# Local attention in another order, expert weight halves made earlier, the last expert's second layer in plain fp32, the gate's marks on VectorE

## The chip, the cores and the metric

The kernel runs on the 8 cores of one Trainium2 chip. Each core takes one image of the batch of eight; the weights are the same for all. The cores exchange nothing. The time of a run is in device microseconds (us) and is that of the slowest core. A core has TensorE (PE), VectorE (DVE), ScalarE (ACT), GpSimd (POOL), SyncE (SP), which here only issues DMAs, and 16 DMA engines. Everything is float32; fp32r is a float32 that TensorE multiplies in one pass.

## The reference

x is (8, 128, 16, 16): 128 channels and 256 pixels per image.

```python
x = x + conv(_gn(x))                  # linear attention over 3x3 depthwise q, k, v; silu; 1x1 out
t = to_tokens(x)                      # (8, 256, 128)
t = t + attn(ln(t))                   # 16 window tokens and 240 feature tokens
t = t + moe(ln(t))

# attn: 8 heads of 16
aw = softmax(Qw . [Kw, chunk of Kf])  # each window token over itself and its 15 features
out_wtok = aw @ [Vw, chunk of Vf]
scores = Qf . [out_wtok of the chunk, 17 neighbours of Kf]
w_wtok = softmax over the chunk of scores[0]
w_fea  = softmax over the 17 of scores[1:]
out_fea = w_wtok * out_wtok + w_fea @ 17 neighbours of Vf

# moe: 8 experts, F = 512, top 2 of the softmax
comb = sum of the two highest softmax(xf @ gate_W + gate_b), at their experts
out  = sum over e of comb[:, e] * (gelu(xf @ W1[e] + b1[e]) @ W2[e] + b2[e])
```

## The kernel before

The kernel is written by hand as one instruction stream for each engine, with semaphores between them; each engine works through its stream in order. Channels lie on the 128 partitions, the 256 pixels along the free axis.

Stages. The convolution block makes `X1` and its normalised form `hn` (L992). The attention block follows: products of `hn` with `q_w`, `k_w` and `av_w` (L528 to L533), `qw` and `qwin` for the window queries (L995, L998), the window scores (L537), whose softmax is `pw` (L771, L1010, L1012), turned and multiplied with `avn` (L565), which gives `owm` and `outw` (L1047, L1051). Beside it runs the local attention in two halves of the 15 blocks of queries: `score_blocks` into the PSUM banks of `SCORE_BANK` (32x32 products, L545), then on DVE `local_max`, `local_shift`, `local_sum`, `local_reciprocal`, `local_divide`, with `local_exp` on ACT between them, all in the SBUF tile `sl`; `turn` on TensorE and `copy_local` on ACT make `plT`, and `local_outputs` (L584) multiplies it with `vw`. `local_heads` on DVE and its counterpart on ACT (L800) copy each block's own heads into `att_local`. A third softmax, over each chunk's scores `ws` (L575, L1064 to L1070, `wn`), gives `att` (L1082). `att` and the two `att_local` go through `wout_c` (L602 to L606), squares and mean (L804, L608) and the reciprocal root (L703, L705) to `hs`, the experts' input. `keep_clock` issues products of zeros on TensorE while it would stand idle; nothing reads them.

Experts. Each fp32 factor is split into a high and a low fp32r half, and a product is three passes: high x high, low weight x high, high weight x low (`PASSES`). The 16 weight tensors (expert e, layer 0 or 1, number 2e + layer) are split early: `high_weights` copies on ACT (L712), `low_weights` subtracts on POOL (L874). For expert e, `hidden(e)` makes 4 tiles of 128 hidden units (L615, 12 passes), ACT applies Gelu into `hid` (L817) and, for tiles 2 and 3 of all experts but 0, a second time into the high half (L819). DVE makes the high half of tiles 0 and 1 (`high_tiles`, L1102) and the low halves (`low_tiles`, L1111), in the pieces that `high_pieces` and `low_pieces` list. `output(e)` adds the 12 passes of the second layer (L639). TensorE's order is hidden(3), output(2), hidden(4), output(3) and so on to hidden(7), output(6), output(7).

Gate. Its product is at L666. DVE, ACT and POOL then work out the two marks (`gate_hot`), the odds and `gate_comb` in steps counted by the semaphore `gate_step`. TensorE turns `gate_comb` (L680), DVE copies it to `combT` (L1162), SP writes it to DRAM and reads it back spread over all partitions, two experts at a time (`share`, L402 to L406). `weigh(e)` on DVE (L1118) waits for its share rows and for `output(e)`, and multiplies; the first is queued in the middle of expert 4's `low_tiles`. POOL adds the products of experts 0 to 5 to `X2` (L912), DVE those of 6 and 7 (L1179), and SP stores `X2`.

Queues around the change: on ACT the copies of weight halves stand between the activations at fixed places, and on POOL low halves 6 to 13 stand behind `att_window` (L883) and ahead of the gate's steps.

## Time and profile before

| | |
|---|---|
| time, median of 3 runs (lowest, highest) | 79.8 us (79.19, 80.17) |
| time of the profiled execution | 79.22 us |
| its span on the slowest core (core 6); the fastest (core 3) | 77.5 us; 74.0 us |
| busy: PE, DVE | 67.0 us (86%), 47.7 us (62%) |
| busy: ACT, POOL | 45.7 us (59%), 39.0 us (50%) |
| chain that ended last, by engine | PE 66%, DVE 17%, ACT 5%, issue 4%, POOL 4% |
| granted TensorE clock, mean: core 6; the other cores | 0.934; 0.968 to 0.977 |

A row of a timeline gives the start in us from the beginning of the span, the duration in us, the engine, the line of the kernel, the operation, output<-inputs, the shape and the count; in square brackets stand the idle time of the engine ahead of it and what ended it. Rows that overlap on one engine do so because its instructions are pipelined. The granted clock is a share of full speed, 1.00 being 2.4 GHz and 0.50 being 1.2 GHz. A wait counts only where the chain passes through it.

### The profile page before, as it was taken

Reading aid. Unit: us, or ns where it says so; the run is one execution under the profiler, and the core shown is the slowest. Engines: PE = TensorE matmul, PEld = TensorE weight load, DVE = VectorE, ACT = ScalarE, POOL = GpSimd, SP = SyncE. Lnnn points to the kernel's source line nnn. Section 1 sums busy time; section 2 is a strip of 40 time slices with the busy share of each in tenths; the row PEclk is TensorE's granted clock in tenths of the full one; section 3 lists DMA queues with packets and bytes.
Section 4 is the critical chain, followed back from the end, with each engine's and each line's share of the span. In section 5 each row is a group of like instructions: output and inputs, shape, how many; then the busy total and the mean of one; then the engine's idle time right before and its main releaser. Section 6 shows DMA issues by size and latency. Waiting matters only on the chain.

```text
span 77.5 us, 1773 instructions; the slowest of 8 cores (74.0 to 77.5 us)
## 1 busy us (share of the span) xinstructions
PE 67.0 (86%) x647; PEld 60.1 (77%) x647; DVE 47.7 (62%) x123; ACT 45.7 (59%) x108; POOL 39.0 (50%) x53
## 2 busy tenths in 40 slices
PE   4999999999987999799725889999899999999530
PEld 4999969999944788699625478999699999897520
DVE  4822229976412243599796007497777699999960
ACT  3204157935757856569690158688939997967000
POOL 6833804999920053006999980007700639948100
PEclk9999999999999955999995556999999999999999
DMA  0998999999700000000000000000001950000001
GB/s 4 260 175 260 284 300 274 310 325 340 263 19 0 4 0 4 0 8 0 0 8 0 0 0 0 0 0 8 0 4 63 278 200 8 0 4 0 0 0 68
DMA packets 2780, 6.73 MB, mean 87 GB/s; under 512 B 450, under 2 KB 979, under 8 KB 2772
## 3 DMA queue, kind: packets, MB, share of 16 engines
q1 hardware_dynamic: 2336, 6.07, 24.9%
q10 hardware_dynamic: 436, 0.55, 3.1%
q8 instruction: 5, 0.08, 0.4%
q14 instruction: 3, 0.02, 0.1%
HBM read 6.48 MB, written 0.14 MB: 85 GB/s over the span
## 4 chain that ended last, share of the span: by engine, by line
PE 66%; DVE 17%; ACT 5%; issue 4%; POOL 4%; DVEq 0%
PE bank L465 11%; PE bank L639 10%; PE bank L615 9%; PE bank L431 7%; DVE hid_split_lo L1111 4%; DVE prod_y L1118 2%; PE bank L419 2%; ACT L749 2%; DVE att L1082 2%; PE bank L608 2%; PE bank L602 2%; PE bank L500 1%; PE bank L451 1%; PE bank L455 1%; PE bank L559 1%
## 5 line engine op out<-in xcount | busy, mean ns | idle before, releaser
L874 POOL TENSOR_TENSOR w_split_lo<-expert,w_split_hi 128x512 fp32r<-128x512 f32 x16 | 20.7, 1322 | 11.2 <-ACT w_split_hi L712 11.2
L817 ACT ACTIVATE hid<-bank,expert 128x256 f32<-128x256 f32 x32 | 13.5, 477 | 3.8 <-PE bank L615 3.8
L1111 DVE TENSOR_TENSOR hid_split_lo<-hid,hid_split_hi 128x512 fp32r<-128x512 f32 (+1 forms) x19 | 12.5, 672 | 0.5 <-ACT hid_split_hi L819 0.3
L639 PE MATMUL bank<-hid_split_hi,w_split_hi 128*128 128x256 f32 x32 | 9.4, 294 | 1.1 <-DVE hid_split_lo L1111 1.1
L712 ACT ACTIVATE w_split_hi<-expert 128x512 fp32r<-128x512 f32 x16 | 9.6, 625 | 0.0
L639 PE MATMUL bank<-hid_split_lo,w_split_hi 128*128 128x256 f32 x32 | 9.1, 285 | 0.0
L615 PE MATMUL bank<-hs_split_hi,w_split_hi 128*128 128x256 f32 x32 | 9.1, 288 | 0.0
L639 PE MATMUL bank<-hid_split_hi,w_split_lo 128*128 128x256 f32 x32 | 8.9, 279 | 0.0
L615 PE MATMUL bank<-hs_split_hi,w_split_lo 128*128 128x256 f32 x32 | 8.8, 279 | 0.0
L615 PE MATMUL bank<-hs_split_lo,w_split_hi 128*128 128x256 f32 x32 | 8.6, 279 | 0.0
L639 PEld LDWEIGHTS bank<-hid_split_hi,w_split_hi 128*128 128x128 f32 x32 | 6.0, 187 | 1.7 <-issue 1.4
L819 ACT ACTIVATE hid_split_hi<-bank,expert 128x256 fp32r<-128x256 f32 x14 | 6.8, 489 | 0.0
L1102 DVE CAST hid_split_hi<-hid 128x512 fp32r<-128x512 f32 (+1 forms) x11 | 5.4, 495 | 1.8 <-ACT hid L817 1.8
L431 PE MATMUL bank<-idle 128*128 128x128 f32 x22 | 5.5, 428 | 1.1 <-DVE idle L918 1.1
L912 POOL TENSOR_TENSOR X<-X,prod_y 128x256 f32<-128x256 f32 x6 | 5.5, 917 | 1.6 <-DVE prod_y L1118 1.0
L431 PEld LDWEIGHTS bank<-idle 128*128 128x128 f32 x22 | 5.1, 332 | 1.3 <-DVE idle L918 1.1
L639 PEld LDWEIGHTS bank<-hid_split_lo,w_split_hi 128*128 128x128 f32 x32 | 6.0, 188 | 0.1
L615 PEld LDWEIGHTS bank<-hs_split_hi,w_split_hi 128*128 128x128 f32 x32 | 6.0, 188 | 0.1
L615 PEld LDWEIGHTS bank<-hs_split_hi,w_split_lo 128*128 128x128 f32 x32 | 6.0, 188 | 0.0
L639 PEld LDWEIGHTS bank<-hid_split_hi,w_split_lo 128*128 128x128 f32 x32 | 6.0, 188 | 0.0
L615 PEld LDWEIGHTS bank<-hs_split_lo,w_split_hi 128*128 128x128 f32 x32 | 5.9, 188 | 0.0
L465 PEld LDWEIGHTS bank<-q_diag,q_cols 128*128 128x128 f32 x36 | 4.1, 192 | 0.4 <-DVE q_cols L944 0.4
(225 smaller groups left out, 142.9 us busy)
## 6 DMA issues: line engine op xcount, KB each, us to landing
expert<-in_expert SPq DMA_DIRECT2D x8, 514.5 KB, 12.3
share<-comb_rows SPq DMA_DIRECT2D x4, 256.0 KB, 3.9
con<-in_const ACTq DMA_DIRECT2D x1, 398.0 KB, 6.1
attn_w<-in_attn SPq DMA_DIRECT2D x1, 324.0 KB, 7.1
conv_w<-in_conv SPq DMA_DIRECT2D x1, 199.0 KB, 5.1
taps_w<-in_taps ACTq DMA_DIRECT2D x1, 137.0 KB, 2.9
X<-in_x SPq DMA_DIRECT2D x1, 128.0 KB, 2.7
out<-X SPq DMA_DIRECT2D x1, 128.0 KB, 1.7
```

Source lines behind the costliest of these rows:

```text
L419: t = transpose(dst[:, k * C:(k + 1) * C], tile(src, first + k), ident[:, :])
L431: mm(bank[i][:, 0:C], idle[:, :], idle[:, :], start=True, stop=True)
L465: t = mm(bank[i][:, n * C:(n + 1) * C], token_tile(cols, side, y, n), tile(diag, side * SIDES + y), start=(side == 0 and y == 0 and n == 0 ...
L615: return mm(P[f], tile(w_split[e][0][a], f), hs_split[b][:, :], start=(a, b) == PASSES[0], stop=(a, b) == PASSES[-1])
L639: t = mm(P[FT + e % Y_BANKS], tile(w_split[e][1][a], f), hid_split[e % 2][b][:, f * PIX:(f + 1) * PIX], start=(f == 0 and (a, b) == PASSES ...
L712: S(w_split[e][layer][0][:, :], raw_weight(e, layer), ACT.Copy).then_inc(w_hi, 1)
L817: S(hid[e % 2][:, pixel], P[f], ACT.Gelu, bias=b1(e, f)).then_inc(gelu_done, 1)
L819: S(hid_split[e % 2][0][:, pixel], P[f], ACT.Gelu, bias=b1(e, f)).then_inc(gelu_hi, 1)
L874: G.tensor_tensor(w_split[e][layer][1][:, :], raw_weight(e, layer), w_split[e][layer][0][:, :].bitcast(F32), ALU.subtract).then_inc(w_read ...
L912: G.tensor_tensor(X2[:, :], X2[:, :], prod_y[e % Y_BANKS][:, :], ALU.add).then_inc(added, 1)
L1102: V.tensor_copy(hid_split[e % 2][0][:, part], hid[e % 2][:, part]).then_inc(hid_hi, 1)
L1111: V.tensor_tensor(low, hid[e % 2][:, part], high.bitcast(F32), ALU.subtract).then_inc(hid_lo, 1)
```

## The change

It does the following.
- Attention: k is projected before q; the window scores are multiplied before the band mask is laid into bank 3; `qwin` is made by one `scalar_tensor_tensor` from PSUM. The window softmax keeps its exponentials in PSUM (`P[2]`), and the first local half does the same (`local_exps`). `local_divide(1)` moves behind the shift of `ws`. The second local half is turned after `local_outputs(0)`, and half of the `vw` products (`window_values`) move ahead of the turn of `pw`. On ACT the `hwin` copies go ahead of `qpar`, `avn` behind the exponential of `pw`, and the exponential of `wn` ahead of the second `plT` copy.
- `keep_clock` issues products of 128 columns instead of 64, 3 instead of 5 at its first place, and two each at three new places instead of two behind `same_head`.
- ACT's high weight halves move earlier: 1 to 5, 6, 7 and 8 stand within the convolution block, 9 and 10 behind the second reciprocal root, 11 and 12 behind `avn`, 13 behind the first `plT` copy, 14 in expert 3. POOL's low halves 0 to 9 stand ahead of `aq`, 10 to 12 ahead of `att_window`, 13 behind it, 14 behind the gate. Half 15 is not made at all.
- Last expert: its second layer is 4 plain fp32 products of the raw weight with `hid`. ACT's second Gelus and DVE's high and low halves for expert 7 go.
- Gate: `gate_hot`'s sum of ranks moves from POOL to DVE; the two POOL steps on the odds have a semaphore of their own (`gate_odds`); the transpose stands behind `output(1)` instead of ahead of its last tile.

The diff is cut to its core; the semaphores' declarations and renumbered counts of `gate_step` are left out.

```diff
             singles = [(f, f + 1) for f in range(FT)]
-            return {0: singles, NE - 1: [(0, FT // 2)] + singles[FT // 2:]}.get(e, [(0, FT // 2), (FT // 2, FT)])
+            return singles if e == 0 else [(0, FT // 2), (FT // 2, FT)]
...
             return local(sl[:, first * KB:last * KB])
+        def local_exps(half):
+            return local_weights(half) if half else local_scores(half)
...
                 for _ in range(count):
-                    mm(bank[i][:, 0:C // 2], idle[:, :], idle[:, 0:C // 2], start=free, stop=free)
+                    mm(bank[i][:, 0:C], idle[:, :], idle[:, :], start=free, stop=free)
...
             mm(bank[6][:, 0:NW], q_w, hn[:, 0:NW], start=True, stop=True).then_inc(qw_proj, 1)
+            mm(P[1], k_w, hn[:, :], start=True, stop=True).then_inc(k_proj, 1)
             mm(P[0], q_w, hn[:, :], start=True, stop=True).then_inc(q_proj, 1)
-            mm(P[1], k_w, hn[:, :], start=True, stop=True).then_inc(k_proj, 1)
...
             t.then_inc(v_proj, 1)
-            mm(bank[3][:, 0:(NB - HB) * KB], ident[:, :], const("bandmask")[:, 0:(NB - HB) * KB], start=True, stop=True)
...
             mm(P[2], qwin[:, :], ak[:, :], start=False, stop=True).then_inc(sw_ready, 1)
+            mm(bank[3][:, 0:(NB - HB) * KB], ident[:, :], const("bandmask")[:, 0:(NB - HB) * KB], start=True, stop=True)
...
             score_blocks(1, HB, NB).then_inc(sl_ready, 1)
+            def window_values(first, last):
+                for g in range(first, last):
+                    t = mm(bank[5][:, g * C:(g + 1) * C], tile(hwin, g), av_w, start=False, stop=True, skip_group_check=True)
+                return t
+            pe.wait_ge(hwin_ready, 2)
+            window_values(0, NG // 2)
...
             turn(bank[0], pw, TILES).then_inc(pwT_ready, 1)
-            pe.wait_ge(hwin_ready, 2)
-            for g in range(NG):
-                t = mm(bank[5][:, g * C:(g + 1) * C], tile(hwin, g), av_w, start=False, stop=True, skip_group_check=True)
-            t.then_inc(vw_proj, 1)
+            window_values(NG // 2, NG).then_inc(vw_proj, 1)
...
             mm(P[6], center[:, :], X1[:, :], start=True, stop=False)
-            keep_clock(6, 5, False)
+            keep_clock(6, 3, False)
...
             mm(bank[0][:, 0:FEA], const("same_head"), prod[:, :], start=True, stop=True).then_inc(ws_ready, 1)
-            keep_clock(6, 2, False)
...
             pe.wait_ge(vw_ready, 1)
-            pe.wait_ge(pl_ready, 2)
-            turn(bank[5], sl, NG // 2, NG // 2).then_inc(plT_ready, 1)
...
                 local_outputs(r, 0)
+            keep_clock(6, 2, False)
+            pe.wait_ge(pl_ready, 2)
+            turn(bank[5], sl, NG // 2, NG // 2).then_inc(plT_ready, 1)
+            keep_clock(6, 2, False)
...
                 local_outputs(r, 1).then_inc(pv_ready, 1)
+            keep_clock(6, 2, False)
...
             hidden(2)
-            for f in range(FT - 1):
-                output_tile(1, f)
+            output(1)
...
             transpose(bank[7][0:TILES * NE, 0:C], gt["comb"][:, :], ident[:, :]).then_inc(combT_ready, 1)
-            output_tile(1, FT - 1).then_inc(y_done, 1)
...
                 output(e - 1)
-            output(NE - 1)
+            pe.wait_ge(expert_in[NE - 1], 16)
+            pe.wait_ge(weighted, NE - Y_BANKS)
+            for f in range(FT):
+                pe.wait_ge(gelu_done, (NE - 1) * FT + f + 1)
+                t = mm(P[FT + (NE - 1) % Y_BANKS], tile(raw_weight(NE - 1, 1), f), tile_pixels(hid[(NE - 1) % 2], f),
+                       start=(f == 0), stop=(f == FT - 1))
+            t.then_inc(y_done, 1)
...
                 S(to, whole, ACT.Copy).then_inc(v_side, 1)
-            high_weights(1, 4)
+            high_weights(1, 6)
...
             S(ek[:, :], k[:, :], ACT.Exp, bias=negkmax[:, :], accum_out=ksum[:, :]).then_inc(ek_ready, 1)
+            high_weights(6, 7)
...
             S(ekT[:, :], P[4], ACT.Copy).then_inc(ekT_copied, 1)
-            high_weights(4, 5)
+            high_weights(7, 8)
...
             nc.scalar.preload_act_table_set("silu_and_others")
+            high_weights(8, 9)
...
             rsqrt(1, rstd2, P[1])
-            high_weights(5, 7)
+            high_weights(9, 11)
+            act.wait_ge(hn_ready, 1)
+            act.wait_ge(pad_zeroed, 3)
+            S(local(hwin[:, KB:(NB - 1) * KB]), stretches(hn[:, NW + QB - HALF:NW + QB - HALF + KB], QB, NB - 2), ACT.Copy).then_inc(hwin_ready, 1)
+            S(edges(hwin, HALF, (NB - 1) * KB), edges(hn, NW, PIX - EDGE), ACT.Copy).then_inc(hwin_ready, 1)
...
-            act.wait_ge(hn_ready, 1)
-            act.wait_ge(pad_zeroed, 3)
-            S(local(hwin[:, KB:(NB - 1) * KB]), stretches(hn[:, NW + QB - HALF:NW + QB - HALF + KB], QB, NB - 2), ACT.Copy).then_inc(hwin_ready, 1)
-            S(edges(hwin, HALF, (NB - 1) * KB), edges(hn, NW, PIX - EDGE), ACT.Copy).then_inc(hwin_ready, 1)
+            act.wait_ge(sw_max, 1)
+            S(P[2], P[2], ACT.Exp, bias=negmax[:, :], accum_out=psum[:, :]).then_inc(pw_exp, 1)
...
             S(avn[:, :], P[7], ACT.Copy).then_inc(avn_ready, 1)
-            act.wait_ge(sw_max, 1)
-            S(pw[:, :], P[2], ACT.Exp, bias=negmax[:, :], accum_out=psum[:, :]).then_inc(pw_exp, 1)
-            high_weights(7, 8)
+            high_weights(11, 13)
...
                 act.wait_ge(sl_shifted, half + 1)
-                S(local_weights(half), local_weights(half), ACT.Exp).then_inc(pl_exp, 1)
+                S(local_exps(half), local_weights(half), ACT.Exp).then_inc(pl_exp, 1)
...
             S(vw[:, :], bank[5][:, :], ACT.Copy).then_inc(vw_ready, 1)
-            high_weights(8, 10)
             copy_local(0, 2)
-            high_weights(10, 11)
-            copy_local(1, 5)
+            high_weights(13, 14)
...
             S(wn[:, :], wn[:, :], ACT.Exp).then_inc(ws_exp, 1)
-            high_weights(11, 12)
+            copy_local(1, 5)
...
                     S(to, pv, ACT.Copy, scale=parity[:, h2:h2 + 1]).then_inc(ready, 1)
-            high_weights(12, 13)
...
             S(sq3[:, :], P[6], ACT.Square).then_inc(sq_ready, 1)
-            high_weights(13, 14)
...
                     S(hid[e % 2][:, pixel], P[f], ACT.Gelu, bias=b1(e, f)).then_inc(gelu_done, 1)
-                    if e > 0 and f >= FT // 2:
+                    if 0 < e < NE - 1 and f >= FT // 2:
                         S(hid_split[e % 2][0][:, pixel], P[f], ACT.Gelu, bias=b1(e, f)).then_inc(gelu_hi, 1)
-                    if e in (3, 4) and f == FT - 1:
-                        high_weights(2 * NE - 5 + e, 2 * NE - 4 + e)
+                    if (e, f) == (3, FT - 1):
+                        high_weights(2 * NE - 2, 2 * NE - 1)
...
-            low_weights(0, 6)
+            low_weights(0, 10)
...
                             ALU.add).then_inc(aq_ready, 1)
+            low_weights(10, 13)
...
             G.tensor_copy(att[:, 0:NW], outw[:, :]).then_inc(att_window, 1)
-            low_weights(6, 2 * NE - 2)
-            pool.wait_ge(gate_step, 7)
-            G.tensor_tensor(by_token(gt["hot"]), ranks[:, :, 0, :], ranks[:, :, 1, :], ALU.add).then_inc(gate_step, 1)
+            low_weights(13, 2 * NE - 2)
...
             pool.wait_ge(gate_tanh, 1)
-            G.tensor_scalar(gt["rec"][:, :], gt["tanh"][:, :], -1.0, 1.0, ALU.mult, ALU.add).then_inc(gate_step, 1)
-            G.tensor_scalar(gt["prob"][:, :], gt["tanh"][:, :], 1.0, None, ALU.add).then_inc(gate_step, 1)
-            pool.wait_ge(gate_step, 11)
+            G.tensor_scalar(gt["rec"][:, :], gt["tanh"][:, :], -1.0, 1.0, ALU.mult, ALU.add).then_inc(gate_odds, 1)
+            G.tensor_scalar(gt["prob"][:, :], gt["tanh"][:, :], 1.0, None, ALU.add).then_inc(gate_odds, 1)
+            pool.wait_ge(gate_odds, 2)
+            pool.wait_ge(gate_step, 9)
...
-            low_weights(2 * NE - 2, 2 * NE)
+            low_weights(2 * NE - 2, 2 * NE - 1)
...
             dve.wait_ge(qw_proj, 1)
-            V.tensor_scalar(qw[:, :], bank[6][:, 0:NW], col("bq"), None, ALU.add).then_inc(qw_ready, 1)
-            dve.wait_ge(qw_ready, 1)
             by_head_query = [C, H, NW]
-            V.tensor_tensor(qwin[:, :].rearrange("p (h q) -> p h q", q=NW), qw[:, :].unsqueeze(1).broadcast_to(by_head_query),
-                            const("headscale").unsqueeze(2).broadcast_to(by_head_query), ALU.mult).then_inc(qwin_ready, 1)
+            V.scalar_tensor_tensor(qwin[:, :].rearrange("p (h q) -> p h q", q=NW), bank[6][:, 0:NW].unsqueeze(1).broadcast_to(by_head_query),
+                                   col("bq"), const("headscale").unsqueeze(2).broadcast_to(by_head_query), ALU.add, ALU.mult).then_inc(qwin_ready, 1)
...
             dve.wait_ge(pw_rec, 1)
-            V.tensor_scalar(pw[:, :], pw[:, :], prec[:, :], None, ALU.mult).then_inc(pw_ready, 1)
+            V.tensor_scalar(pw[:, :], P[2], prec[:, :], None, ALU.mult).then_inc(pw_ready, 1)
...
                 dve.wait_ge(pl_exp, half + 1)
-                V.tensor_reduce(lsum[:, first:last], local_weights(half), AX.X, ALU.add).then_inc(pl_sum, 1)
+                V.tensor_reduce(lsum[:, first:last], local_exps(half), AX.X, ALU.add).then_inc(pl_sum, 1)
...
                 dve.wait_ge(pl_rec, half + 1)
-                V.tensor_tensor(local_weights(half), local_weights(half), per_query(lrec, half), ALU.mult).then_inc(pl_ready, 1)
+                V.tensor_tensor(local_weights(half), local_exps(half), per_query(lrec, half), ALU.mult).then_inc(pl_ready, 1)
...
             local_reciprocal(1)
-            local_divide(1)
...
             V.tensor_tensor(weights, scores, per_chunk(wmax), ALU.subtract).then_inc(ws_shifted, 1)
+            local_divide(1)
...
             low_tiles(0, 3, 4)
+            dve.wait_ge(gate_step, 7)
+            V.tensor_tensor(by_token(gt["hot"]), ranks[:, :, 0, :], ranks[:, :, 1, :], ALU.add).then_inc(gate_step, 1)
             high_tiles(1, 0, 2)
-            dve.wait_ge(gate_step, 10)
+            dve.wait_ge(gate_odds, 2)
...
             WEIGHED_AFTER = {(4, 0): (0,), (4, 1): (1,), (5, 0): (2,), (5, 1): (3,), (6, 0): (4,), (6, 1): (5,)}
-            for e in range(3, NE):
+            for e in range(3, NE - 1):
```

## Rows read from the trace of the kernel before

**Rows 1.** The head of the page

```profile
span 77.5 us, 1773 instructions; the slowest of 8 cores (74.0 to 77.5 us)
```

**Rows 2.** Stretches, core 6: length, busy by engine, granted clock, DMA share, GB/s

```profile
26.00:28.00 2.00, 1.95 (x13) 1.61 (x13) 1.03 (x3) 1.39 (x3) 1.05 (x1) 0.84 0.00 0
...
40.00:42.00 2.00, 0.50 (x1) 0.50 (x2) 1.93 (x5) 0.61 (x2) 2.00 (x2) 0.75 0.00 0
...
46.00:48.00 2.00, 2.00 (x7) 1.63 (x6) 0.99 (x3) 1.93 (x3) 0.57 (x1) 0.54 0.00 0
```

**Rows 3.** The same view of core 0

```profile
40.00:42.00 2.00, 1.84 (x5) 1.60 (x6) 0.59 (x4) 0.00 (x0) 2.00 (x2) 0.62 0.00 0
42.00:44.00 2.00, 1.53 (x4) 0.80 (x3) 0.00 (x0) 0.90 (x2) 1.93 (x3) 0.52 0.00 0
```

**Rows 4.** Timeline of core 6 around L602 and the first expert product

```profile
41.50 1.19 PE L602 MATMUL bank<-att,folded 128*128 128x256 f32 x2 [2.25 <-DVE att L1082]
...
47.87 0.45 PE L615 MATMUL bank<-hs_split_hi,w_split_hi 128*128 128x256 f32 x1
```

**Rows 5.** Timeline of core 6, local attention, DVE and POOL

```profile
35.40 0.41 DVE L1036 TENSOR_TENSOR sl<-sl,lrec 128x256 f32<-128x256 f32 x1
...
35.84 6.64 POOL L874 TENSOR_TENSOR w_split_lo<-expert,w_split_hi 128x512 fp32r<-128x512 f32 x5
...
36.70 0.81 DVE L1036 TENSOR_TENSOR sl<-sl,lrec 128x224 f32<-128x224 f32 x1
...
37.44 0.40 DVE L1064 TENSOR_REDUCE wmax<-bank 128x16 f32<-128x240 f32 x1
...
40.02 1.33 DVE L1082 TENSOR_TENSOR att<-wn,outr 128x240 f32<-128x240 f32 x1
```

**Rows 6.** Timeline of core 6, the gate's transpose

```profile
56.36 0.28 PE L680 MATMUL bank<-ident,gate_comb 128*16 128x128 f32 x1 [0.51 <-POOL gate_comb L901]
```

**Rows 7.** Chain that ended last, core 6, in order of time

```profile
57.05 1.40 PE bank L615 x12
```

**Rows 8.** Timeline of core 6, the end

```profile
71.26 0.28 PE L639 MATMUL bank<-hid_split_lo,w_split_hi 128*128 128x256 f32 x1
...
72.61 0.36 PE L639 MATMUL bank<-hid_split_hi,w_split_hi 128*128 128x256 f32 x1 [1.07 <-DVE hid_split_lo L1111]
...
74.36 0.48 DVE L1118 SCALAR_TENSOR_TENSOR prod_y<-bank,expert,share 128x256 f32<-128x256 f32 x1 [0.29 <-PE bank L639]
```

**Rows 9.** Timeline of core 0, TensorE, from L602 to the first expert product

```profile
40.16 0.88 PE L602 MATMUL bank<-att,folded 128*128 128x256 f32 x2 [2.26 <-DVE att L1082]
...
44.02 0.60 PE L609 MATMUL bank<-att,attn_w 128*128 128x256 f32 x2
44.45 0.57 PE L610 MATMUL bank<-att_local,attn_w 128*128 128x240 f32 x2
...
45.75 0.35 PE L615 MATMUL bank<-hs_split_hi,w_split_hi 128*128 128x256 f32 x1 [0.32 <-DVE hs_split_hi L1088]
```

**Rows 10.** The tile `share`: landings on core 1, then core 6

```profile
DMA to landing us min/median/max: 5.2/6.1/7.1
...
DMA to landing us min/median/max: 3.6/3.9/4.3
```

**Rows 11.** Timeline of core 1, DVE, the first `weigh`

```profile
61.69 0.48 DVE L1118 SCALAR_TENSOR_TENSOR prod_y<-bank,expert,share 128x256 f32<-128x256 f32 x1 [0.94 <-DMA share<-comb_rows]
```

**Rows 12.** Timeline of core 6, ACT in the convolution block

```profile
17.02 0.39 ACT L737 ACTIVATE bank<-qT 128x256 f32<-128x256 f32 x1 [1.34 <-DVE qT L970]
...
18.76 0.38 ACT L741 ACTIVATE ekT<-bank 128x256 f32<-128x256 f32 x1 [0.83 <-PE bank L419]
...
22.56 0.38 ACT L748 ACTIVATE silu<-bank 128x256 f32<-128x256 f32 x1 [0.77 <-PE bank L510]
```

**Rows 13.** The tile `expert`, core 6: ns min/median/max; landing in us

```profile
L712 ACT ACTIVATE w_split_hi<-expert x16: 612/620/664, 12.4 to 62.5; 128x512 fp32r<-128x512 f32 x16
...
DMA to landing us min/median/max: 8.4/12.3/15.2
```

24 lines of the change are left out of this document (13 added, 11 removed).

## The prediction

> **What bounds the kernel now.** The page's head first: the slowest core needs 77.5 us, the fastest 74.0 [rows 1]. The metric is the slowest, core 6, so I looked for what sets it apart, in the stretches with their granted clock. Core 6 is at 0.50, the 1.2 GHz level, from about 27.4 on for a while, and again from 41.0 to 47.8 [rows 2]. Core 0 is low once only, from 40.5 to 43.9 [rows 3], and the other six are like core 0. All eight fell near L602, for which TensorE had stood 2.25 us waiting for `att` [rows 4]. Core 6's first fall had no such gap before it. So short gaps can bring one too, and with eight cores some core meets it.
>
> The timeline then gives three places where a wait sets the end. (a) Up to L602 runs a chain through DVE, ACT and PE: projections, window softmax, local softmax, `att`. GpSimd works through the weights' low halves beside it, one after another at 1.33 each, and VectorE operations whose two inputs both lie in SBUF take longer: the second `local_divide` 0.81 against 0.41 for the first, the `att` product 1.33 [rows 5]. (b) From L680 on TensorE runs nearly back to back, 0.51 us of waiting before L680 [rows 6], then blocks of 12 passes in 1.40 us [rows 7] with small gaps on late low halves of `hid`. (c) At the end expert 7's second layer waits 1.07 us for DVE's halves [rows 8].
>
> **Part 1, the tail.** Expert 7's second layer becomes 4 plain fp32 products instead of 12 fp32r passes, straight from `hid` and the raw weight. DVE's copy and three subtractions for expert 7 go, and so does weight half 15 on ACT and POOL. A plain product of 256 columns holds the queue 0.43 us at full clock (L609 at 44.02, L610 at 44.45, [rows 9]): 4 x 0.43 = 1.72 against the 1.40. Before, output 6's last pass starts at 71.26 and leaves the queue 1.40 / 12 later, at 71.38; output 7 starts at 72.61 and `weigh(7)` at 74.36 [rows 8]. That is 2.98 us from 71.38: 1.23 of gap, 1.40 of passes, 0.35 of drain and semaphore. After it is 1.72 + 0.35 = 2.07. **Saved 0.9.** Expert 7's Gelus are made in ACT while output 6 runs, one tile ahead each; if that cover failed, one Gelu, under 0.5. `weigh(6)` and its addition, under 1.0 (0.48 for the first, [rows 8]), now lie inside the 1.72.
>
> **Part 2, gate and expert stage.** The rank sum moves from POOL to DVE, where it is one small instruction, and POOL's chain needs not wait for it. The transpose stands behind the whole of `output(1)` instead of before its last tile (0.35). Its operand is ready somewhat earlier and wanted 0.35 later: the 0.51 stall goes. **Saved 0.5.** POOL's low half 15, an instruction of over a microsecond in the middle of DVE's expert 4, goes too. From 57.05, ten blocks of 1.40 [rows 7] would end at 71.05; the tenth ends, by the same measure, at 71.26 + 0.28 = 71.54. I take these 0.5 as gained as well. **Together 1.0**, bounds 0 (DVE stays as late) and 1.1. One thing gets tighter: the share rows are issued off `combT`, which comes only 0.15 earlier, while the experts run 0.5 earlier; `weigh(0)` loses 0.35 of slack. On core 1 the first share lands 5.2 us after its issue, on core 6 after 3.6 [rows 10]; core 1's DVE waits 0.94 for it [rows 11], core 6's not at all. On the late cores the lost collision with half 15 pays for the 0.35. I leave the 1.0.
>
> **Part 3, early weight halves.** ACT now makes halves 4 and 5 in its wait at L737 (1.34), half 6 at L741 (0.83) and half 8 at L748 (0.77) [rows 12], each copy 0.62 and a second one close behind [rows 13]. They fit with 0.1 to 0.2 to spare. The data are there: the eight loads, issued from 2.2 us on, land 8.4 to 15.2 later [rows 13], so about one each 1.6 us from 10.6; the third near 14 is wanted at 15.7, the fifth near 17 at 21.8. **Cost 0**; if a cover failed, under 0.4. In return POOL has only halves 10 to 12 beside the local softmax's first half, and 13 beside its second, instead of one after another to beyond 42 [rows 5].
>
> **Part 4, the order of the attention**, in core 6's times. k goes before q, the window scores before the band mask, and `qwin` is one instruction read from PSUM. The scores product ends about 0.5 earlier and `pw` with it. Then ACT has the `pwT` copy and TensorE the local scores in the way; I get `prod` 0.33 earlier. `wmax` no longer stands behind `local_divide(1)` (0.81) and starts at 36.55 instead of 37.44 [rows 5], the shifted scores are ready at 37.4. Now `local_divide(1)` stands before `wsum`. POOL takes half 13 as soon as ACT has made it, about 37.1, and holds until 38.4. The divide still has two SBUF inputs, and as with the 0.81 row it can finish only 0.4 behind the POOL instruction, near 38.8. So `wsum` starts as late as before, and the gain up to there is spent. What stands is behind it: the second turn at 38.9, `plT` copy, `local_outputs`, the first `local_heads` at 40.1 (queued ahead of `att` on DVE, so `att` waits for it), then `att` in 0.4 instead of 1.33: L602 at 40.85 against 41.50. **Saved 0.65.** Bounds: 0 (another collision of the kind at `prod`), and 1.7 if the divide does not collide (L602 at 39.8).
>
> The Trainium skill, SBUF — State Buffer, section "SBUF: two separate sides", says that a VectorE instruction with two SBUF inputs and a GpSimd one that reads SBUF lock each other out for the whole instruction. By it the step gives the 0.65, and the 1.7 cannot be. The trace's 1.33 for `att` agrees.
>
> **Part 5, the clock.** The idle products are now 128 columns wide, and two each stand behind `local_outputs(0)`, the second turn and `local_outputs(1)`. The 2.25 us gap goes, but in its place I get 1.3 us before the second turn and 0.3 before the outputs, with 1.2 us of 32x32 products between. No row shows such a stretch; it lies between core 6's first fall and the eight that followed the long gap. Holding the clock is worth this: from L602 to the first expert product it is 5.59 us on core 0 (40.16 to 45.75, [rows 9]) and 6.37 on core 6 (41.50 to 47.87, [rows 4]), against 4.1 if its four products took what they take at full clock (0.43 for 256 columns; on core 0 the first takes 0.67 and the fourth 0.85): 1.5 and 2.3. **I take 0.8**: the slowest core still falls, but once and like core 0, not for 6.8 us. Bounds 0 and 2.3.
>
> **Sum**, against the profiled execution (79.22 us, its span 77.5 and 1.7 around it): 0.9 + 1.0 + 0.65 + 0.8 = 3.35, span 74.15, time 75.9. The median before is 79.8, 0.6 above that execution, so 76.4 by it. I say 76.1.
>
> **Rivals.**
> - The clock holds on every core. For: the long gap is gone on all. Against: core 6's first fall, and the 1.3. Core 6 gains 2.3 instead of 0.8: 74.6. If the divide also slips past POOL, 1.05 less, 73.6. Chance 0.27.
> - The local stage gives nothing: divide and `prod` both wait out POOL, the outputs come late, the clock falls as before. Only 1.9 is left: 77.9 by the median, 77.3 by the profiled one. For: DVE and POOL are both full from 34 to 38. Against: `att` alone is 0.9 shorter. Chance 0.15.
> - The change does not do what it says beyond the tail: DVE is as late in experts 4 to 6 as TensorE is early, and the local stage and the clock give nothing. Only 0.9 stays: 78.9. Chance 0.05.
> - Slower: the share rows land late. `weigh(0)` blocks DVE, behind it stand expert 4's low halves, and for those output 4. The experts have about 1 us of slack there, so the 3.35 is spent, and the sign turns, when `weigh(0)` waits 4.4 us. Core 1 would wait 0.94 + 0.35 = 1.3 with a landing of 5.2, so that is a landing of 8.3 us; at 11 it would be 82.5. For: all cores fetch their rows at about one time. Against: the longest first landing among the rows is 5.2. Chance 0.03.
>
> **Chances.** Forecast 0.50, then 0.27, 0.15, 0.05, 0.03. The first three reach from 73.6 to 77.9; 74.0 to 77.9 leaves out the last 0.08 and a little of the fast edge. A measurement can tell about 2% from no change, so below 78.2 is faster. That is the first three, 0.92, less 0.02 for what spills over: 0.90 faster, 0.07 within, 0.03 slower.
>
> **What would show it.** Tail: 2.1 us from output 6's end to `weigh(7)`, no wait of TensorE. Gate: no wait before the transpose. Local: `att` near 0.4, `local_divide(1)` near 1.4, the first `wout_c` product 0.65 earlier. Clock: whether cores fall to 0.50 behind the local outputs. I am wrong if every core holds the clock, if ACT waits for a weight load ahead of `bank` or `silu`, or if `weigh(0)` waits over 1.5.

## The result, and the profile after

The changed kernel needs 74.36 us (median of 4 runs, 74.17 to 74.55), beside 79.5 for the kernel before in the same rounds: a ratio of 0.936 (95% interval 0.926 to 0.945). The forecast was 76.1, within 74.0 to 77.9. Timed again, beside experiments 2 and 6 and the second half of 9, it needed 74.85 (73.87 to 75.56), ratio 0.944 (0.933 to 0.955). Medians, lowest and highest are over all executions of a kernel, ratios and their intervals over those in the faster of its two states alone.

The page of the slowest core, number 5 (head, TensorE's busy time, its granted clock over 40 slices, the chain by engine):

```profile
span 72.7 us, 1760 instructions; the slowest of 8 cores (69.6 to 72.7 us)
...
PE 65.6 (90%) x647; PEld 58.7 (81%) x647; DVE 43.5 (60%) x119; ACT 44.7 (61%) x105; POOL 36.6 (50%) x51
...
PEclk9999999999999995599999999999999999999997
...
PE 81%; DVE 7%; ACT 6%; issue 2%; DVEq 0%
```

One dip of the clock, to the lower level of 0.50, is left behind the first 11 us (what the clock does in those stands in the last section). The second one of [rows 2], over the first `wout_c` product and to the first expert product, is gone. The clock records of all eight cores show that it is gone everywhere, and that the dip left, from 27.4 or 27.5 us to 30.9, belongs to cores 3 and 5 only:

```profile
core 0: 69.6 us, clock 1.000
...
core 3: 72.7 us, clock 0.970
core 4: 70.6 us, clock 1.000
core 5: 72.7 us, clock 0.970
```

The same stretches as [rows 2], now of core 5 (length, busy by engine, granted clock):

```profile
26.00:28.00 2.00, 1.95 (x12) 1.74 (x12) 0.75 (x2) 1.97 (x6) 1.68 (x2) 0.85 0.00 0
28.00:30.00 2.00, 2.00 (x8) 1.69 (x7) 0.69 (x3) 0.59 (x3) 0.47 (x1) 0.50 0.00 0
...
40.00:42.00 2.00, 2.00 (x65) 1.88 (x60) 1.18 (x5) 0.95 (x4) 0.00 (x0) 1.00 0.00 0
42.00:44.00 2.00, 1.53 (x8) 1.05 (x7) 0.00 (x0) 0.69 (x2) 0.00 (x0) 1.00 0.00 0
```

Lines have moved: L602 is L611 now, L615 is L624, L639 is L648, L680 is L690, L874 is L886, L1118 (`weigh`) is L1126; the fp32 products are L700. The timeline of core 5, DVE, through the local attention answers to [rows 5]:

```profile
35.46 0.41 DVE L1045 TENSOR_TENSOR sl<-bank,lrec 128x256 f32<-128x256 f32 x1
...
36.95 0.41 DVE L1071 TENSOR_REDUCE wmax<-bank 128x16 f32<-128x240 f32 x1 [0.23 <-PE bank L582]
...
37.72 1.17 DVE L1045 TENSOR_TENSOR sl<-sl,lrec 128x224 f32<-128x224 f32 x1
38.81 0.39 DVE L1076 TENSOR_REDUCE wsum<-wn 128x16 f32<-128x240 f32 x1
...
40.26 0.28 DVE L1084 TENSOR_SCALAR att_local<-bank,con 128x64 f32<-128x64 f32 x1 [0.56 <-PE bank L590]
40.46 0.40 DVE L1090 TENSOR_TENSOR att<-wn,outr 128x240 f32<-128x240 f32 x1
```

`att` takes 0.40 instead of 1.33. The second `local_divide` takes 1.17, and GpSimd's half 13 runs beside it:

```profile
37.38 1.26 POOL L886 TENSOR_TENSOR w_split_lo<-expert,w_split_hi 128x512 fp32r<-128x512 f32 x1 [1.58 <-ACT w_split_hi L727]
```

TensorE of the same core, from the last turn to the first expert product:

```profile
38.94 0.44 PE L423 MATMUL bank<-ident,sl 128*128 128x128 f32 x2 [0.68 <-DVE sl L1045]
...
40.50 0.71 PE L430 MATMUL bank<-idle 128*128 128x128 f32 x4
41.05 0.62 PE L611 MATMUL bank<-att,folded 128*128 128x256 f32 x2
...
45.22 0.36 PE L624 MATMUL bank<-hs_split_hi,w_split_hi 128*128 128x256 f32 x1 [0.32 <-DVE hs_split_hi L1096]
```

The 2.25 us gap of [rows 4] is filled or gone, and from L611 to L624 it is 4.17 us instead of 6.37. From here to the last output TensorE does not wait again, also not before the transpose (at 53.28; [rows 6] had 0.51), and from 50.6 on the chain is blocks of 12 passes. The last pieces answer to [rows 8]:

```profile
64.92 1.42 PE bank L624 x12
66.34 1.42 PE bank L648 x12
67.76 1.74 PE bank L700 x8
69.58 0.49 DVE prod_y L1126
```

**Where the 5 us went.** Three stretches can be read off every core of every profiled execution, whatever happened elsewhere: *attention*, from the first projection (before L528, after L532) to the first `wout_c` product; *mix*, from there to the first expert product; *experts*, from there to `weigh(7)`. On the slowest core of each:

```
             start  attention   mix   experts   weigh(7) at
before, c6    27.0       14.5   6.4      26.5     74.4
after,  c5    27.2       13.8   4.2      24.4     69.6
```

0.7 + 2.2 + 2.1, less 0.2 for the later start, are the 4.8 between the spans, 77.5 and 72.7. On a core without the dip at 27.4 us the attention takes 12.9 before and 12.2 after. So "dip 1", the low clock from 27.4 us on, costs 1.6 in either kernel (14.5 against 12.9, 13.8 against 12.2). "Dip 2" is the one in the mix, and costs 1.2 (core 1 before, 5.3) to 2.2 (core 6, 6.4) against the 4.2 without it. Dip 2 was on all eight cores before and is on none after.

### The profile page after: what moved, and what is told of

It is laid out like the page before. It is cut to its first block, busy times and chain, and to the rows that moved or that the text cites. A ratio compares the mean times of both kernels' runs of the same rounds, so it can differ in the third digit from the quotient of the medians.

```text
span 72.7 us, 1760 instructions; the slowest of 8 cores (69.6 to 72.7 us)
## 1 busy us (share of the span) xinstructions
PE 65.6 (90%) x647; PEld 58.7 (81%) x647; DVE 43.5 (60%) x119; ACT 44.7 (61%) x105; POOL 36.6 (50%) x51
## 4 chain that ended last, share of the span: by engine, by line
PE 81%; DVE 7%; ACT 6%; issue 2%; DVEq 0%
PE bank L624 16%; PE bank L648 14%; PE bank L469 11%; PE bank L435 7%; PE bank L700 2%; PE bank L423 2%; DVE sl L1045 2%; ACT L766 2%; PE bank L549 2%; PE bank L560 1%; PE bank L430 1%; PE bank L504 1%; PE bank L455 1%; PE bank L533 1%; ACT rstd L718 1%
## 5 line engine op out<-in xcount | busy, mean ns | idle before, releaser
L886 POOL TENSOR_TENSOR w_split_lo<-expert,w_split_hi 128x512 fp32r<-128x512 f32 x15 | 18.7, 1268 | 6.2 <-ACT w_split_hi L727 6.2
L1119 DVE TENSOR_TENSOR hid_split_lo<-hid,hid_split_hi 128x512 fp32r<-128x512 f32 (+1 forms) x16 | 10.5, 668 | 0.4 <-ACT hid_split_hi L831 0.2
L624 PE MATMUL bank<-hs_split_hi,w_split_hi 128*128 128x256 f32 x32 | 9.1, 288 | 0.3 <-DVE hs_split_hi L1096 0.3
L624 PE MATMUL bank<-hs_split_hi,w_split_lo 128*128 128x256 f32 x32 | 8.9, 281 | 0.0
L727 ACT ACTIVATE w_split_hi<-expert 128x512 fp32r<-128x512 f32 x15 | 8.7, 621 | 0.0
L624 PE MATMUL bank<-hs_split_lo,w_split_hi 128*128 128x256 f32 x32 | 8.7, 282 | 0.0
L648 PE MATMUL bank<-hid_split_lo,w_split_hi 128*128 128x256 f32 x28 | 8.1, 288 | 0.0
L648 PE MATMUL bank<-hid_split_hi,w_split_hi 128*128 128x256 f32 x28 | 7.9, 282 | 0.0
L648 PE MATMUL bank<-hid_split_hi,w_split_lo 128*128 128x256 f32 x28 | 7.9, 281 | 0.0
L624 PEld LDWEIGHTS bank<-hs_split_hi,w_split_hi 128*128 128x128 f32 x32 | 6.0, 189 | 0.7 <-issue 0.7
L624 PEld LDWEIGHTS bank<-hs_split_hi,w_split_lo 128*128 128x128 f32 x32 | 6.0, 188 | 0.0
L624 PEld LDWEIGHTS bank<-hs_split_lo,w_split_hi 128*128 128x128 f32 x32 | 5.9, 188 | 0.0
L831 ACT ACTIVATE hid_split_hi<-bank,expert 128x256 fp32r<-128x256 f32 x12 | 5.9, 489 | 0.0
L648 PEld LDWEIGHTS bank<-hid_split_lo,w_split_hi 128*128 128x128 f32 x28 | 5.3, 188 | 0.2
L648 PEld LDWEIGHTS bank<-hid_split_hi,w_split_lo 128*128 128x128 f32 x28 | 5.3, 188 | 0.0
L648 PEld LDWEIGHTS bank<-hid_split_hi,w_split_hi 128*128 128x128 f32 x28 | 5.3, 188 | 0.0
L1110 DVE CAST hid_split_hi<-hid 128x512 fp32r<-128x512 f32 (+1 forms) x10 | 4.3, 426 | 1.3 <-ACT hid L829 1.3
```

What stands on the lines that cost most here:

```text
L624: return mm(P[f], tile(w_split[e][0][a], f), hs_split[b][:, :], start=(a, b) == PASSES[0], stop=(a, b) == PASSES[-1])
L648: t = mm(P[FT + e % Y_BANKS], tile(w_split[e][1][a], f), hid_split[e % 2][b][:, f * PIX:(f + 1) * PIX], start=(f == 0 and (a, b) == PASSES ...
L727: S(w_split[e][layer][0][:, :], raw_weight(e, layer), ACT.Copy).then_inc(w_hi, 1)
L831: S(hid_split[e % 2][0][:, pixel], P[f], ACT.Gelu, bias=b1(e, f)).then_inc(gelu_hi, 1)
L886: G.tensor_tensor(w_split[e][layer][1][:, :], raw_weight(e, layer), w_split[e][layer][0][:, :].bitcast(F32), ALU.subtract).then_inc(w_read ...
L1110: V.tensor_copy(hid_split[e % 2][0][:, part], hid[e % 2][:, part]).then_inc(hid_hi, 1)
```

## The experiments

Experiments 2 and 6, the second half of 9 and the changed kernel again ran beside the kernel before at 79.7, the others beside it at 79.8. The times depend on which cores meet a dip and on when they reach the first projection, and both differ from execution to execution, so the three stretches carry the verdicts. They are in one table behind the texts.

**1. The idle products as before, in the changed kernel.**

```diff
-    mm(bank[i][:, 0:C], idle[:, :], idle[:, :], start=free, stop=free)
+    mm(bank[i][:, 0:C // 2], idle[:, :], idle[:, 0:C // 2], start=free, stop=free)
```
and 5 and 2 of them at the old places, none around the second turn and the outputs.

> The changed kernel with TensorE's idle products as before (64 columns wide instead of 128, five and two at the old places, none around the second turn and behind local_outputs(1)); nothing else differs. Theory (wider and later idle products hold the granted clock): the cores fall again at the first hidden products (L611 of the changed kernel), and the time is that of my sum with the clock term lost again, 1.0 to 1.5 us more, 75.4 to 75.9. Rival (the shorter local chain alone, att 0.40 instead of 1.33, holds the clock): clock 1.00 on most cores at L611 and 74.4, within 0.3.

77.21 (76.61 to 77.84). All eight cores fall in the mix again, which takes 5.2 to 6.1 instead of 4.2; attention and experts are as in the changed kernel, within 0.2, on seven of them and on core 1 the experts take 0.4 more. By the medians it costs 2.4 to 2.8, more than expected, by the mix 1.0 to 1.9. The slowest core of the profile, number 2, loses 1.4 in the mix and starts its projection 0.9 later than core 5 of the changed kernel did. In the changed order of the attention it is the idle products that hold the clock, not the shorter chain.

**2. Only their width.** The first diff above alone, with places and counts of the changed kernel.

> The changed kernel with its idle products 64 columns wide, at the changed kernel's places and counts. It splits the run with the old idle products, where every core fell in the stretch from L609 to L622. Theory (the places hold the clock, two products after the second turn and two behind local_outputs(1)): few cores fall after L611, time within 0.4 of the changed kernel's. Rival (the columns hold it): most cores fall, 5.0 to 5.7 from L611 to L624 instead of 4.2, time 1.5 to 2.8 more.

76.78 (76.34 to 77.33), ratio to before 0.969 (0.957 to 0.980), 1.9 above the changed kernel beside it. Seven of eight cores fall in dip 2, the mix takes 5.6 to 6.4 on them. The rival: with 64 columns the places don't hold the clock. Core 0 of this run, the same view as above:

```profile
40.00:42.00 2.00, 2.00 (x27) 1.79 (x17) 1.03 (x5) 1.00 (x4) 0.00 (x0) 0.50 0.00 0
42.00:44.00 2.00, 1.84 (x5) 1.01 (x3) 0.00 (x0) 0.12 (x1) 0.00 (x0) 0.50 0.00 0
```

At full clock two narrow products keep TensorE busy for nearly as long as two wide ones. Core 1 of this run, then core 5 of the changed kernel:

```profile
37.43 0.66 PE L430 MATMUL bank<-idle 128*128 128x64 f32 x4
...
37.56 0.71 PE L430 MATMUL bank<-idle 128*128 128x128 f32 x4
```

**3. The gap filled, in the kernel before.** Nothing else of the change.

```diff
                 local_outputs(r, 1).then_inc(pv_ready, 1)
+            fill(6, 9)
```
`fill`, a helper of three lines beside `keep_clock`, issues nine products of 128 columns on `idle` here.

> The kernel before with nine idle products of 128 columns behind local_outputs(1), into the 2.25 us in which TensorE waits for att; they leave the result as it is. Theory (the 2.25 us of idling is what makes the clock fall over L602 to L615): granted clock 1.00 there on most cores, and the time falls by the clock term, 1.5 to 2.3, from 79.5 to 77.2 to 78.0. Rival (the fall comes from the whole sparse stretch of the attention, or from elsewhere): the clock falls as before and the time stays within 0.4 of 79.5.

77.31 (77.08 to 77.49), ratio 0.970 (0.942 to 0.998). No core falls at 27.4 or in the mix, which takes 4.2 on all eight; the attention stays 12.9. The experts take 26.5, where before they took 26.4 to 26.5 on four cores and 27.1 on the four that waited for their share rows; here none waits. The fill and the product it waited for, core 6:

```profile
39.50 2.27 PE L431 MATMUL bank<-idle 128*128 128x128 f32 x18
41.84 0.67 PE L608 MATMUL bank<-att,folded 128*128 128x256 f32 x2
```

So half of the change's gain, 2.5, came in the kernel before by one call. Its interval is wide, the eight mix lengths are not: they are 1.1 to 2.1 shorter. That dip 1 is absent as well may be chance, since only one core of eight had it before.

**4. The early weight halves alone, in the kernel before.**

```diff
-            high_weights(1, 4)
+            high_weights(1, 6)
...
-            low_weights(0, 6)
+            low_weights(0, 10)
...
+            low_weights(10, 13)
             pool.wait_ge(outw_ready, 1)
```
and the rest of both schedules as in the changed kernel.

> The kernel before with the early weight halves alone (ScalarE's and GpSimd's schedule of the changed kernel, the attention's order as before). Theory (GpSimd's halves 6 to 12 no longer run while DVE reads two SBUF inputs, so att takes 0.40 instead of 1.33 and the local chain is shorter): 0.9 less, 78.6, and up to 2 less where the clock then holds at L602. Rival (the early halves cost ScalarE time ahead of the scores and move nothing else): 79.5 or 0.3 more.

77.05 (76.09 to 77.21). The attention takes 11.3, 1.6 less than before and 0.8 *less than in the whole change*. Only two of eight cores fall in dip 2 in the profile, although the idle products are the narrow ones: in this order the shorter chain holds the clock on the other six. Its wait for `att` is half as long as before. TensorE, DVE and GpSimd of core 0:

```profile
38.19 0.67 PE L602 MATMUL bank<-att,folded 128*128 128x256 f32 x2 [1.11 <-DVE att L1081]
```

```profile
34.94 0.39 DVE L1035 TENSOR_TENSOR sl<-sl,lrec 128x224 f32<-128x224 f32 x1
...
35.68 0.41 DVE L1065 TENSOR_TENSOR wn<-bank,wmax 128x240 f32<-128x240 f32 x1
...
37.65 0.40 DVE L1081 TENSOR_TENSOR att<-wn,outr 128x240 f32<-128x240 f32 x1
```

```profile
35.66 1.26 POOL L872 TENSOR_TENSOR w_split_lo<-expert,w_split_hi 128x512 fp32r<-128x512 f32 x1 [1.56 <-ACT w_split_hi L712]
```

Divide and `att` both take 0.4, and half 13 (35.66 to 36.92) lies beside `wn`, which has an input in PSUM and keeps its 0.41.

**5. Half 13 behind the divide, in the changed kernel.**

```diff
+            pool.wait_ge(pl_ready, 2)
             low_weights(13, 2 * NE - 2)
```

> The changed kernel with GpSimd's half 13 put behind local_divide(1), nothing else. Theory (the two collide in SBUF, 1.17 instead of 0.41 for the divide, and the divide lies on the path to att): the divide takes 0.41 to 0.5, wsum and turn start 0.7 earlier, L611 starts 0.5 to 0.8 earlier, 73.6 to 73.9. Rival (half 13 then collides with att, or the path goes over ScalarE's exponential): the divide is shorter but L611 isn't earlier, 74.4 within 0.2.

73.48 (73.31 to 75.56); attention 11.4 on the cores without dip 1 and 13.1 instead of 13.8 on those with it, the divide 0.38 (core 0):

```profile
36.70 0.38 DVE L1046 TENSOR_TENSOR sl<-sl,lrec 128x224 f32<-128x224 f32 x1
37.26 0.40 DVE L1077 TENSOR_REDUCE wsum<-wn 128x16 f32<-128x240 f32 x1 [0.17 <-ACT wn L807]
```

The theory: 0.8 of the attention comes back.

**6. The divide back ahead of `wmax`, in the changed kernel.**

```diff
             local_reciprocal(1)
+            local_divide(1)
...
-            local_divide(1)
             dve.wait_ge(ws_exp, 1)
```

> The changed kernel with local_divide(1) back ahead of the window's maximum, nothing else. Theory (late half 13 gave 0.85 of L532 to L611, 11.35 instead of 12.2, since the divide no longer ran beside GpSimd's half; the place of the divide does the same, as in the kernel before with early halves, where half 13 ran beside wmax and wn at 0.40 and 0.41): divide about 0.40, L532 to L611 11.3 to 11.5, time about 0.85 under the changed kernel's. Rival (the divide ahead of the maximum delays wmax and wn by 0.4, and the chain to att by as much): 11.7 to 12.0, time 0.2 to 0.5 under.

73.82 (72.23 to 75.05), 1.0 under the changed kernel beside it; attention 11.3. That undoes one move of the change and saves 0.9; the other moves of the attention, idle products included, are worth 0.1 (11.27 against 11.35 in experiment 4). What it doesn't do is reach the end whole: the experts take up to 25.1 here instead of 24.4, and four cores wait 0.7 to 1.0 for their share rows. Core 0:

```profile
56.93 0.48 DVE L1126 SCALAR_TENSOR_TENSOR prod_y<-bank,expert,share 128x256 f32<-128x256 f32 x1 [1.00 <-DMA share<-comb_rows]
```

Their first landing takes 4.9 us from the issue on this core:

```profile
DMA to landing us min/median/max: 4.9/5.7/6.4
```

and 0.7 of the 0.9 comes back as a delay of output 4 and what follows it.

**7. The last expert's second layer, both ways.** In the kernel before, the plain fp32 products and all that goes with them (half 15, second Gelus, low halves) alone; in the changed kernel, all of it undone.

```diff
-            output(NE - 1)
+            for f in range(FT):
+                pe.wait_ge(gelu_done, (NE - 1) * FT + f + 1)
+                t = mm(P[FT + (NE - 1) % Y_BANKS], tile(raw_weight(NE - 1, 1), f), hid[(NE - 1) % 2][:, f * PIX:(f + 1) * PIX],
+                       start=(f == 0), stop=(f == FT - 1))
...
-                    if e > 0 and f >= FT // 2:
+                    if 0 < e < NE - 1 and f >= FT // 2:
```

> The kernel before with the plain fp32 second layer of the last expert alone. My forecast's term for the tail: 0.9 less, 79.5 to 78.6. Rival (with the gate's wait and a slow clock ahead of it, the tail's saving is eaten by a wait of weigh(7) for weigh(6) on DVE): at most 0.3 less, 79.2.

> The changed kernel with the last expert's second layer in three passes again, with its weight half 15, its second Gelus and DVE's low halves. My forecast's term for the tail: 0.9 more, 75.3 (from output 6's end to weigh(7) 2.98 instead of 2.07). Rival (only the exposed wait for the low half was worth anything, plain fp32 costs as much as three passes): 0.4 more, 74.8.

In the kernel before 78.45 (78.21 to 79.39), experts 25.0 to 25.4 instead of 26.4 to 27.1: 1.5 by the shortest of each. In the changed kernel 76.06 (74.58 to 77.11), 1.2 to 1.7 more by the medians where 0.9 was expected; experts 25.65 at the shortest instead of 24.35: 1.3. The wait is back as it was (core 1):

```profile
66.02 0.36 PE L648 MATMUL bank<-hid_split_hi,w_split_hi 128*128 128x256 f32 x1 [1.06 <-DVE hid_split_lo L1113]
```

The last pass of output 6 starts there at 64.68, so its end is 64.80, and `weigh(7)` starts at 67.77: 2.97, against 1.98 in the changed kernel (core 0: last pass at 64.38, `weigh(7)` at 66.48). That is 1.0; the other 0.3 is small waits ahead. Three of the eight cores take 26.3, and they are those on which `weigh(0)` waits for its row, 0.3 to 1.0. On core 0, one of them, it waits 0.32. The low half of expert 4's `hid` behind it then lies beside GpSimd's half 15 (57.67 to 58.95), takes 1.64 (from 57.86 on) where it takes 0.68 without it, and TensorE waits 0.38.

**8. The gate's transpose and rank sum as before, in the changed kernel.**

```diff
-            output(1)
+            for f in range(FT - 1):
+                output_tile(1, f)
             pe.wait_ge(gate_step, GATE_STEPS)
             transpose(bank[7][0:TILES * NE, 0:C], gt["comb"][:, :], ident[:, :]).then_inc(combT_ready, 1)
+            output_tile(1, FT - 1).then_inc(y_done, 1)
```
with the sum of the ranks on GpSimd.

> The changed kernel with the transpose of the gate's rows ahead of output(1)'s last tile again and the sum of the ranks on GpSimd again. My forecast's term for this wait: 0.5 more, 74.9, all of it as a wait of the transpose for gate_comb. Rival (the gate's chain has caught up by itself, since the early weight halves free GpSimd): the transpose waits under 0.1 and the time is the same, 74.4 within 0.2.

75.15 (74.13 to 76.65), ratio to before 0.935 (0.901 to 0.969), which the times alone don't tell from the changed kernel. The experts take 25.1 on every core, 0.8 more. The wait of [rows 6] is back, core 0:

```profile
51.66 0.28 PE L692 MATMUL bank<-ident,gate_comb 128*16 128x128 f32 x1 [0.50 <-POOL gate_comb L918]
```

The last pass ahead of it starts at 50.88 and leaves the queue at 51.00, the transpose starts at 51.66: 0.66 of the 0.8. The rest is the start after a stop: the next pass, at 51.76, holds the queue for 0.19 instead of 0.12.

**9. Four more idle products around the second normalisation,** two before the local bias and two behind it, for dip 1; alone, and together with experiment 5. The product that lays the window's mask moves ahead of the wait for the squares as well.

```diff
+            mm(P[2], ident[:, :], const("wmask"), start=True, stop=False)
...
-            mm(P[2], ident[:, :], const("wmask"), start=True, stop=False)
+            keep_clock(2, 2, False)
             pe.wait_ge(rows_in, 2 * 16)
             for g in range(NG):
                 local_bias(g)
+            keep_clock(2, 2, False)
```

> The changed kernel with four more idle products around the second normalisation (two ahead of and two behind the local bias), and the window's mask product put ahead of the wait for the squares. Theory (the low clock at 27.4 to 30.8 on two of eight cores is what makes them the slowest, 72.7 against 69.6 to 70.6): no core falls there, the slowest core takes 70.6 to 71.2 and the time is 72.4 to 73.0. Rival (the idling lies elsewhere, or the slowest core is another each time): a core falls there as before and the time is 74.4 within 0.3.

> The changed kernel with half 13 put behind local_divide(1) and with four more idle products around the second normalisation, both together. Theory (the two edits act in different stretches, the first takes 0.85 off every core, the second keeps the clock at 27.4 on every core and so takes 1.6 off the one or two cores that fall): no core low at 27 to 31, slowest core 70.5 to 71.2, 72.3 to 73.0. Rival (the slowest core is then one that starts late from its transfers or waits for its shares, as with the idle products alone): the slowest core's span 71.0 to 72.0 and 73.0 to 73.6.

Alone 74.35 (73.52 to 75.77): no core of the profile has dip 1, and still the median is that of the changed kernel. The slowest cores of the profile, 0 and 3 at 71.8, start their projection at 28.0 and 27.8 instead of 27.2. Only one or two of eight cores had dip 1 without these products, so one profile is little proof that they hold that stretch. Together with the late half 13 73.21 (72.54 to 74.51), ratio to before 0.922 (0.910 to 0.935). That is the lowest median, but it is not told apart from 73.48 and 73.82 of experiments 5 and 6. The six executions don't decide between theory and rival: three lie in the theory's 72.3 to 73.0, the median and one in the rival's 73.0 to 73.6. In the profile, which is of the slowest of them (74.51), no core has dip 1 or 2, and the slowest core, number 3, spans 72.8. Core 3 starts its projection at 29.3 us, core 7 at 26.4. The difference is there from the beginning. TensorE of core 3, then of core 7:

```profile
10.60 1.06 PE L462 MATMUL bank<-y,qk_wt 128*128 128x256 f32 x2
11.45 1.06 PE L463 MATMUL bank<-y,qk_wt 128*128 128x256 f32 x2
12.30 0.83 PE L464 MATMUL bank<-y,conv_w 128*128 128x256 f32 x2
12.97 4.18 PE L469 MATMUL bank<-q_diag,q_cols 128*128 128x128 f32 x36
...
8.93 0.67 PE L462 MATMUL bank<-y,qk_wt 128*128 128x256 f32 x2
9.44 0.59 PE L463 MATMUL bank<-y,qk_wt 128*128 128x256 f32 x2
9.87 0.59 PE L464 MATMUL bank<-y,conv_w 128*128 128x256 f32 x2
10.54 4.29 PE L469 MATMUL bank<-q_diag,q_cols 128*128 128x128 f32 x36
```

**The table.** The changed kernel was also run again as it is:

> The changed kernel as it is, beside the other three on one chip: 74.4 within 0.5, 12.2 from the projection (L532) to att's first product (L611) on a core without the low clock at 27.4, 4.2 from L611 to the first hidden product (L624), 24.4 from there to weigh(7).

Length of each stretch in the profiled execution. Attention is that of the cores without dip 1; "dips" is how many of the eight cores have dip 1 and dip 2:

```
                               attention    mix        experts      dips   median us
before                         12.9         5.3-6.4    26.4-27.1    1, 8   79.5
before + fill (3)              12.9         4.2        26.5         0, 0   77.3
before + early halves (4)      11.3         4.2-5.1    26.4-27.1    1, 2   77.1
before + fp32 tail (7)         12.9         5.4-6.4    25.0-25.4    1, 8   78.5
after                          12.2         4.2        24.4-24.5    2, 0   74.4
after, again                   12.2         4.2        24.4         1, 0   74.9
after, old idle products (1)   12.2-12.3    5.2-6.1    24.4-24.7    2, 8   77.2
after, narrow idle (2)         12.1-13.2    4.2-6.4    24.4-24.9    3, 7   76.8
after, old tail (7)            12.2         4.2        25.7-26.3    2, 0   76.1
after, old gate (8)            12.2         4.2        25.1         1, 0   75.2
after, half 13 late (5)        11.4         4.2        24.4-25.1    3, 0   73.5
after, divide first (6)        11.3         4.2        24.4-25.1    0, 0   73.8
after, more idle (9)           12.1         4.2        24.4-25.0    0, 0   74.4
after, more idle + late 13     11.3         4.2        24.4-25.0    0, 0   73.2
```

## Why the prediction came out as it did

**Part 1, the tail: right, a little low.** 2.07 was forecast from output 6's end to `weigh(7)`; it is 1.98, and the old form measured 2.97 in the changed kernel. The saving is 1.0 there, where I said 0.9.

**Part 2, gate and experts: the sum right, its split not.** Forecast 1.0 together, 0.5 of it for the transpose and 0.5 for the late halves. Measured: 0.8 for the transpose (experiment 8), and 0.3 in the changed kernel, 0.5 in the one before, for the small waits that go with half 15 and the last expert's halves (experiment 7), so 1.1 to 1.3. Parts 1 and 2 together were 1.9, and the experts became 2.1 shorter. The share rows lost slack, as forecast: `weigh(0)` waits 0.5 and 0.2 on cores 6 and 7, not on the slowest. "On the late cores the lost collision with half 15 pays for the 0.35" is borne out. Before, a wait of 0.4 on core 5 pushed the low half behind it beside half 15, as in experiment 7, and cost 0.6; after, 0.5 on core 6 costs 0.15. It pays only as long as the rows are this early: with the attention 0.9 faster they are 0.7 to 1.0 late, which costs up to 0.7 (experiment 6).

**Part 3, early weight halves: cost 0 right, worth misplaced.** I gave them no gain of their own and booked the attention's under Part 4. Experiment 4 says that they are more than the whole of it: alone they save 1.6 of the attention, and with everything else added 0.7 is left.

**Part 4, the attention: 0.65 forecast, 0.7 measured, and by the collision named; what the order is worth was wrong.** "The divide still has two SBUF inputs, and as with the 0.81 row it can finish only 0.4 behind the POOL instruction, near 38.8": half 13 ends at 38.64, the divide at 38.89. Core 5 starts its attention 0.26 later than core 6 did; less that, `wmax` starts at 36.69 (forecast 36.55) and L611 at 40.79 (forecast 40.85). Experiments 5 and 6 bear the collision out from both sides: take half 13 away from the divide, or the divide from half 13, and 0.8 to 0.9 comes back, against the 1.05 between my 0.65 and its bound of 1.7. The Trainium skill, SBUF — State Buffer, section "SBUF: two separate sides", says that two such instructions lock each other out; by it the divide had to end after half 13, and the trace agrees: it ends 0.25 behind it, where alone it takes 0.38. Beside the same half, `wn` with an input in PSUM keeps 0.41 (experiment 4). But the 0.65 was booked as the worth of the new order. On top of the early halves the order costs 0.8 (12.17 against 11.35): moving `local_divide(1)` costs 0.9, all the rest gives 0.1. The new order without the early halves was not run.

**Part 5, the clock: this is the step that missed.** "**I take 0.8**: the slowest core still falls, but once and like core 0, not for 6.8 us", on the ground that 1.3 us of gap before the second turn and a sparse stretch behind it would bring a fall. From the first local outputs to the second turn it is 1.3 in the trace too, but the idle products fill half of it and 0.68 stays idle; no core fell there, in either profile of the changed kernel. Between core 6 before and core 5 after the term is 2.2, near my upper bound of 2.3 (on the other cores, 1.2 to 1.4), and the first rival (0.27, "the clock holds on every core", 74.6) is what happened. With 2.3 for 0.8 the sum is 3.35 + 1.5 = 4.85, a span of 72.65; measured 72.7. I had named the width of the new idle products and given it no part in the forecast. Experiments 1 and 2 show that it decides here: at 64 columns seven of eight cores fall in the same places. I was right that the slowest core still falls "once", but at another place: what is left is dip 1, of which I said only that some core meets it. That the time stayed in the range, 0.4 inside its fast end, is because the range was made to hold the first rival too.

**The rivals.** The local stage gave 0.7 and not nothing; the expert stage was not as late as TensorE was early; the share rows were nowhere near the 8.3 us landing that would have turned the sign.

## What to carry to other kernels

When a profile shows a stretch at the low clock, try the fill before anything else is rebuilt: nine idle products of 128 columns in a 2.25 us wait gave 2.5 us here by the medians, 1.1 to 2.1 in the stretch itself. Narrow ones were not tried in that wait; in the changed kernel products of 128 columns held the clock and those of 64 did not. Fit GpSimd's long instructions beside vector instructions that read PSUM, and keep them off those with two SBUF inputs; which of two neighbours moves doesn't matter (experiments 5 and 6). A change can hide a loss: one move of this one cost 0.9, and only undoing it alone showed that. On eight cores the end is set by whichever core has the worst moment, so compare stretches core by core: a saving of 0.8 was plain in them where the times' interval could not tell it.
